# Graph attention layer on one core: exponents and the index row read from PSUM, a later merge, more banks for the last node blocks, node weights fetched during the first turns

### What does this kernel compute?

```python
q = (feat @ Wq.T + bq).reshape(n, H, HD)
k = (feat @ Wk.T + bk).reshape(n, H, HD)
v = (feat @ Wv.T + bv).reshape(n, H, HD)
score = jnp.einsum('ehd,ehd->eh', q[edge_dst], k[edge_src])
score = jnp.clip(score / math.sqrt(HD), -10.0, 10.0)
ex = jnp.exp(score - smax[edge_dst])
alpha = ex / segment_sum(ex, edge_dst)[edge_dst]
wv = segment_sum(alpha[:, :, None] * v[edge_src], edge_dst).reshape(n, C)
x = feat + wv @ Wp.T + bp
h = _layernorm(x, ln_g, ln_b)
h = gelu(h @ W1.T + b1, approximate=False) @ W2.T + b2
return _layernorm(feat + (x + h))
```

### Which lines change?

- `exponent` writes its result twice: to `bank5` (columns from 264) and, as before, to `ev`, where `sums` needs it. `weight` reads the copy in `bank5`. Row 0..31, which `onehots` compares with, is also copied to `bank5` once and read there.
- Since TensorE writes `bank5` in `merge`, waits are added: `merge` waits for the weighting, `weight` for the next batch's exponents and in odd slots for the copy of the sums, `exponent` for the merge three batches back, `onehots` for exponents. TensorE issues `q_rows` ahead of `merge`; VectorE issues `onehots` ahead of `weight`. The copy and the store of a pair's sums move from even to odd steps, the load of node sums from step 1 to step 2.
- The node weights are fetched in turns 0 and 1 in pieces, and the biases are split in turn 0, where they were awaited ahead of all turns; the query weights and bias rows are fetched after the fourth unit of the first stage.
- The last two superblocks use the four banks of `quad` and `bank4`; GELU with its bias is taken from PSUM directly, an eighth at a time; the last output is computed, normalised and stored in two halves.

```diff
+EX_COL = ACC
+IOTA_COL = EX_COL + 2 * TILES * H
 # SyncE, before the turns
-            for w, wT, k in ((wp_sb, wpT, KC), (w1_sb, w1T, KC), (w2_sb, w2T, FC)):
-                sp.dma_start(w[:].rearrange("p (k n) -> p k n", k=k),
-                             wT.rearrange("(k p) n -> p k n", p=P)).then_inc(s_w3, 16)
...
 # SyncE, edges(turn)
-                    if i % 2 == 0 and exists((n - 4) // 2 if isinstance(n, int) else n, PAIRS):
+                    if i % 2 == 1 and exists(4 * turn + i // 2 - 2, PAIRS):
                         store_sums(4 * turn + i // 2 - 2, (i // 2 + 2) % 4)
+                    if isinstance(turn, int):
+                        load_weights(turn, i)
-                    if i == 1 and exists(turn - 1, SUPERBLOCKS):
+                    if i == 2 and exists(turn - 1, SUPERBLOCKS):
                         load_node_sums(turn - 1)
...
+            def load_weights(turn, i):
+                if (turn, i) == (0, 5):
+                    sp.dma_start(wp_sb[:] ...).then_inc(s_wp, 16)
+                if (turn, i) in ((0, 7), (1, 1)):
+                    k = turn
+                    sp.dma_start(w1_sb[:, k * HIDDEN:(k + 1) * HIDDEN], w1T[k * P:(k + 1) * P, :]).then_inc(s_w1, 16)
+                if (turn, i) in ((1, 3), (1, 5)):
+                    ...                                   # one half of w2
...
 # TensorE
             def merge(n, slot, p):
                 half = slot % 2
+                if exists(n + 1, BATCHES):
+                    pe.wait_ge(s_ev, n + 2)
...
+                    if exists(n + 1, BATCHES):
+                        q_rows(n + 1, (i + 1) % SLOTS, 2 * turn + (i + 1) // 4 + 1)
                     if exists(n - 3, BATCHES):
                         merge(n - 3, (i - 3) % SLOTS, 4 * turn + (i - 3) // 2)
-                    if exists(n + 1, BATCHES):
-                        q_rows(n + 1, (i + 1) % SLOTS, 2 * turn + (i + 1) // 4 + 1)
...
-            pe.wait_ge(s_w3, 16 * 7)
-            pe.wait_ge(s_bias, 2)
+            pe.wait_ge(s_wq, 16)
             pe.wait_ge(s_chk, 11)
...
             # the last superblock, after its hidden rows
+            for a, bank in enumerate((bank5, bank6)):
+                rows = bank[:, 0:C]
+                bias_matmul(rows, 2 * C)
+                for f in range(FC):
+                    if a == 0:
+                        pe.wait_ge(f_tail, FC + f + 1)
+                    done = nc.tensor.matmul(rows, hid[:, f, a * P:(a + 1) * P], w2_sb[:, f * C:(f + 1) * C],
+                                            start=False, stop=(f == FC - 1))
+                done.then_inc(f_f2, 1)
 # ScalarE
             def exponent(n, slot):
                 act.wait_ge(s_clip, n + 1)
+                if exists(n - 3, BATCHES):
+                    act.wait_ge(s_mrg, n - 2)
                 if exists(n - 4, BATCHES):
                     act.wait_ge(s_part, n - 3)
+                first = EX_COL + slot % 2 * TILES * H
+                nc.scalar.activation(bank5[:, first:first + TILES * H], clipped[:, slot % 2], ACT.Exp, scale=SCALE)
                 nc.scalar.activation(ev[:, slot % 4, :, C:ACC], ...)
...
+            def last_gelus(s):
+                act.wait_ge(f_f2, s)
+                for f in range(FC):
+                    act.wait_ge(f_f1, 4 * s + f // 2 + 1)
+                    nc.scalar.activation(hid[:, f], quad[:, (2, 3, 0, 1)[f // 2], f % 2 * SB:(f % 2 + 1) * SB],
+                                         ACT.Gelu, bias=b1_sb[:, f:f + 1]).then_inc(f_tail, 1)
...
-                    if i % 2 == 0:
+                    if i % 2 == 1:
                         p = 4 * turn + i // 2 - 2
                         if exists(p, PAIRS):
                             copy_sums(p, (i // 2 + 2) % 4)
 # VectorE
             def onehots(p, slot):
+                if exists(p - 3, PAIRS):
+                    dve.wait_ge(s_exp, 2 * p - 4)
...
-                                        iota_row[:, 0:WIN].unsqueeze(1).broadcast_to([P, PAIR_TILES, WIN]),
+                                        bank5[:, IOTA_COL:IOTA_COL + WIN].unsqueeze(1)
+                                        .broadcast_to([P, PAIR_TILES, WIN]),
...
-            def weight(n, slot):
-                dve.wait_ge(s_exp, n + 1)
+            def weight(n, slot, p):
+                dve.wait_ge(s_exp, n + 2 if exists(n + 1, BATCHES) else n + 1)
+                if slot % 2 == 1 and exists(p - 1, PAIRS):
+                    dve.wait_ge(s_accc, p)
+                first = EX_COL + slot % 2 * TILES * H
                 nc.vector.tensor_tensor(ev[:, slot % 4, :, 0:C].rearrange("p i (h d) -> p i h d", d=HD),
                                         kv[:, slot, :, C:2 * C].rearrange("p i (h d) -> p i h d", d=HD),
-                                        ev[:, slot % 4, :, C:ACC].unsqueeze(3).broadcast_to([P, TILES, H, HD]),
+                                        bank5[:, first:first + TILES * H].rearrange("p (i h) -> p i h", h=H)
+                                        .unsqueeze(3).broadcast_to([P, TILES, H, HD]),
                                         ALU.mult).then_inc(s_ev, 1)
```

More of the change, by code:

```diff
@@ L159, in gnn_program @@
         s_bq = sem("qkv_biases_in")
-        s_w3 = sem("node_weights_in")
+        s_wq = sem("q_weights_in")
+        s_rows = sem("node_rows_in")
+        s_wp = sem("out_weights_in")
+        s_w1 = sem("ffn1_weights_in")
+        s_w2 = sem("ffn2_weights_in")
         s_wqkv = sem("qkv_weight_parts")
@@ L181, in gnn_program @@
         s_kv = [sem(f"kv_in{t}") for t in range(SLOTS)]
+        s_iota = sem("iota_in_psum")
         s_oh = sem("onehots_ready")
@@ L217, in gnn_program @@
         f_gelu = sem("gelu_done")
+        f_tail = sem("last_gelus_done")
         f_f2 = sem("ffn2_done")
@@ L305, in divide_sums, with wv_transposes, copy_wvT @@
                                            rden[:].unsqueeze(3).broadcast_to([P, 2, H, HD]), ALU.mult)
-        def wv_transposes():
+        def wv_transposes(bank=bank6):
             for a in range(2):
                 for k in range(KC):
-                    last = nc.tensor.transpose(bank6[:, (a * KC + k) * P:(a * KC + k + 1) * P],
+                    last = nc.tensor.transpose(bank[:, (a * KC + k) * P:(a * KC + k + 1) * P],
                                                wv[:, a, k * P:(k + 1) * P], ident[:])
             return last
-        def copy_wvT():
-            return nc.scalar.activation(wvT[:], bank6[:], ACT.Copy)
+        def copy_wvT(bank=bank6):
+            return nc.scalar.activation(wvT[:], bank[:], ACT.Copy)
         def bias_matmul(rows, col):
-            nc.tensor.matmul(rows, one_row[:], bias_hi[:, col:col + 2 * C], start=True, stop=False)
-            nc.tensor.matmul(rows, one_row[:], bias_lo[:, col:col + 2 * C], start=False, stop=False)
+            cols = slice(col, col + rows.shape[1])
+            nc.tensor.matmul(rows, one_row[:], bias_hi[:, cols], start=True, stop=False)
+            nc.tensor.matmul(rows, one_row[:], bias_lo[:, cols], start=False, stop=False)
         def out_projection():
@@ L347, in scale_hT, with ffn1_pair @@
             return last
-        def ffn1_pair(pair):
+        def ffn1_pair(pair, bank=bank7):
             for j in range(2):
@@ L352, in ffn1_pair @@
                 for k in range(KC):
-                    last = nc.tensor.matmul(bank7[:, j * SB:(j + 1) * SB],
+                    last = nc.tensor.matmul(bank[:, j * SB:(j + 1) * SB],
                                             w1_sb[:, k * HIDDEN + f * P:k * HIDDEN + (f + 1) * P],
@@ L356, in ffn1_pair, with bias_pair @@
             return last
-        def bias_pair(pair):
+        def bias_pair(pair, bank=bank7):
             for j in range(2):
                 f = 2 * pair + j
-                last = nc.scalar.activation(hid[:, f], bank7[:, j * SB:(j + 1) * SB], ACT.Identity,
+                last = nc.scalar.activation(hid[:, f], bank[:, j * SB:(j + 1) * SB], ACT.Identity,
                                             bias=b1_sb[:, f:f + 1])
@@ L366, in gelu_hidden, with ffn2_part @@
             return nc.scalar.activation(hid[:], hid[:], ACT.Gelu)
-        def ffn2_part(fs):
+        def ffn2_part(fs, bank=bank6):
             if fs[0] == 0:
-                bias_matmul(bank6[:], 2 * C)
+                bias_matmul(bank[:], 2 * C)
             for f in fs:
                 for a in range(2):
-                    last = nc.tensor.matmul(bank6[:, a * C:(a + 1) * C], hid[:, f, a * P:(a + 1) * P],
+                    last = nc.tensor.matmul(bank[:, a * C:(a + 1) * C], hid[:, f, a * P:(a + 1) * P],
                                             w2_sb[:, f * C:(f + 1) * C], start=False,
@@ L376, in ffn2_part, with output_sum @@
             return last
-        def output_sum():
-            return nc.vector.tensor_tensor(z[:], bank6[:].rearrange("p (a c) -> p a c", c=C), xx[:], ALU.add)
+        def output_sum(bank=bank6):
```

(157 more changed lines are left out.)

19 lines of the change are left out of this document (12 added, 7 removed).

### Where does the old version spend its time?

The page is one execution under the profiler, slowest core; times in us unless marked ns, Lnnn a source line. Parts: engine busy times, 40 slices in busy tenths (PEclk is TensorE's granted clock), DMA queues, the critical chain, the costliest instruction groups (busy, mean ns, idle before and its releaser), DMA issues. The chain is left out here.

```text
span 1836.2 us, 26209 instructions
## 1 busy us (share of the span) xinstructions
PE 1173.2 (64%) x6559; PEld 777.4 (42%) x6559; DVE 1025.2 (56%) x1813; ACT 405.2 (22%) x964; POOL 819.8 (45%) x806
## 2 busy tenths in 40 slices
PE   7916547476576475576576577657666657657676
PEld 6702325254344353344344344434444434434454
DVE  6716466376366465476365376546556647547532
ACT  2101012122212122222212212212221222222231
POOL 0064553553544544645454456463474454455200
PEclk9956678788788797797788798888888879779897
DMA  6885654554654644655554556474475565555310
GB/s 214 273 260 147 189 165 145 172 162 138 184 146 143 195 144 138 203 154 169 162 163 144 177 160 197 141 209 151 128 219 154 150 186 157 148 180 162 105 29 19
DMA packets 167651, 297.49 MB, mean 162 GB/s; under 512 B 37207, under 2 KB 110261, under 8 KB 167606
## 3 DMA queue, kind: packets, MB, share of 16 engines
q0 software_dynamic: 62720, 205.57, 37.8%
q1 hardware_dynamic: 104886, 91.41, 16.4%
HBM read 261.73 MB, written 35.13 MB: 162 GB/s over the span
## 5 line engine op out<-in xcount | busy, mean ns | idle before, releaser
L292 POOL DMA_INDIRECT kv<-kv_rows,src_sb x784 | 816.3, 1041 | 890.4 <-DMA src_sb<-edge_src 505.6
L1130 DVE TENSOR_TENSOR prod<-kv,quad 128x1024 f32<-128x1024 f32 x196 | 238.3, 1216 | 437.7 <-remote 286.1
L353 PE MATMUL bank<-hT,w_sb 128*128 128x256 f32 x800 | 260.8, 482 | 310.3 <-issue 176.5
L353 PEld LDWEIGHTS bank<-hT,w_sb 128*128 128x128 f32 x800 | 181.1, 238 | 381.3 <-issue 249.3
L902 ACT ACTIVATE staged<-bank 128x392 f32<-128x392 f32 (+2 forms) x200 | 98.0, 490 | 998.5 <-issue 777.1
L1149 DVE TENSOR_TENSOR ev<-kv,ev 128x1024 f32<-128x1024 f32 x196 | 239.1, 1220 | 0.2 <-ACT ev L908 0.2
L1137 DVE TENSOR_REDUCE score<-prod 128x32 f32<-128x1024 f32 x196 | 237.1, 1210 | 0.1
L373 PE MATMUL bank<-w_sb,hid 128*128 128x256 f32 x800 | 192.6, 391 | 0.0
L318 PE MATMUL bank<-bias_hi,one_row 1*128 1x512 f32 x50 | 30.6, 613 | 232.1 <-ACT wvT L315 198.4
L722 PE MATMUL quad<-qwin,staged 32*128 32x256 f32 x1568 | 148.0, 448 | 32.6 <-issue 22.4
L373 PEld LDWEIGHTS bank<-w_sb,hid 128*128 128x128 f32 x800 | 149.0, 193 | 37.0 <-issue 18.8
(11 more groups left out here) (93 smaller groups left out, 1094.4 us busy)
## 6 DMA issues: line engine op xcount, KB each, us to landing
qwin<-q_rows SPq DMA_DIRECT2D x784, 32.0 KB
kv_rows<-kv_out SPq DMA_DIRECT2D x25, 512.0 KB, 3.1
kv<-kv_rows,src_sb POOLq DMA_INDIRECT x784
agg_rows<-acc_sb SPq DMA_DIRECT2D x98, 82.5 KB
xT_sb<-xT SPq DMA_DIRECT2D x25, 256.0 KB, 3.9
agg_in<-agg_rows SPq DMA_DIRECT2D x24, 264.0 KB
xq_sb<-xT SPq DMA_DIRECT2D x24, 256.0 KB
q_rows<-q_next SPq DMA_DIRECT2D x24, 256.0 KB
```

The source lines that it names most:

```text
L292: return nc.gpsimd.indirect_dma_start(out=rows, out_offset=None, in_=kv_dram, in_offset=bass.IndirectOffsetOnAxis(ap=index, axis=0))
L353: last = nc.tensor.matmul(bank7[:, j * SB:(j + 1) * SB], w1_sb[:, k * HIDDEN + f * P:k * HIDDEN + (f + 1) * P], hT[:, k], start=(k == 0), ...
L1130: nc.vector.tensor_tensor(prod[:, slot % 2].rearrange("p (i c) -> p i c", c=C), kv[:, slot, :, 0:C], quad[:, :, 0:C], ALU.mult).then_inc(s ...
```

### How long did it take before?

| what | value |
|---|---|
| median of 3 runs | 1839.53 us (1809.57 to 1849.04) |
| profiled execution, its own time | 1838.0 us |
| its span | 1836.2 us |
| PE matmul busy | 1173.2 us (64%) |
| DVE busy | 1025.2 us (56%) |
| GpSimd busy | 819.8 us (45%) |
| ACT busy | 405.2 us (22%) |
| granted TensorE clock, mean | 0.817 |
| DMA, share of 16 engines: gathers (q0) / the rest (q1) | 37.8% / 16.4% |

### What happened to the run time?

The edit cost 18.5% of the run time.

The changed kernel is slower by nearly a fifth: 2157.48 us median of 10 runs (2149.81 to 2161.79), beside 1827.53 us (1808.06 to 1849.51) of the kernel before in the same comparison. The ratio is 1.1854, 95% interval 1.181 to 1.190. The profiled execution after spans 2151.2 us, that of before 1836.2 us. Medians here are of all runs, while ratios compare only the fast ones of two states in which an execution can fall, so a ratio can differ by up to 1% from the quotient of the medians beside it.

What follows compares the result with a forecast made beforehand. No engine is busy throughout the edge stage; each half turn is a gather burst plus the steps behind it. Savings of 20 + 15 + 5 = 40 us off 1839.5 were forecast as 1798 us, range 1750 to 1842.

Steps and rivals of the forecast that it cites:

- Whatever shortens the burst should pay: Edge stage: each half turn is a burst of sixteen gathers plus the steps behind it; shortening the burst should pay.
- stretched gathers: Edge stage: one weighting operand in PSUM mostly removes stretching, 75 us of GpSimd work; a quarter, 20 us, reaches the end.
- The waits that tighten the order: Edge loop, strongest rival: weighting's waits and delayed merge add 0.3 us to each of 196 steps, 1860 us; slower: 0.07.
- The second exponent: ScalarE in the edge stage: writing the exponent twice costs about 0.2 us a batch, off the path.
- The stores of sums moved by half a pair: Edge loop: moving the stores of sums by half a pair is roughly neutral.
- The end, 15 us by more banks and output in halves: Last feed-forward passes: four banks, GELU read from PSUM and output by halves should save about 15 us.
- The head, 5 us by later fetches of weights and biases: Kernel start: bias parts wait until 109.1; without those transfers 5 us, as the second batch waits for gathers anyway.

### Why was the prediction wrong?

The prediction was 1798 us, range 1750 to 1842, with a chance of 0.07 for slower. Measured: 2157.48 us, ratio 1.185 to the kernel before.

**The main cause.** The kernel lost the overlap of arithmetic with gathers. A half turn is a train of sixteen gathers and the steps behind it. In the changed kernel the train goes out unbroken, one gather each 1.25 us, and within its first 8 us TensorE's semaphore increments begin to come late and SyncE's 20 ns instructions take 0.7 us, until about 3 us behind the last gather. Two parts of the change make this costly. With the operands in PSUM, VectorE's weighting and one-hot compare no longer hold GpSimd up, and late signals become more frequent (294 of TensorE's 1007 increments over 10 us late instead of 126). And the added waits leave VectorE little that it can do before that point. All 42 half turns counted take about 41 us, where 26 of 42 took under 36.

Each part does it nearly alone. With every new wait kept and the operands back in SBUF (gathers of 1027 ns), the kernel took 1.128 times the time of before. With the old waits and the weighting replaced by a shorter product with a constant, which does not slow the gathers (965 ns instead of 1047), it took 1.120 times. The whole change took 1.155 times in the same kind of comparison, 2162.39 us. A further kernel shows what they have in common: with the whole change in place and only a pause of GpSimd between groups of four gathers, until their rows have landed, it took 1773.24 us, 0.943 times the time of before. What in the chip holds the signals up was not found, nor whether the pause helps by the rate of issues or by the lighter load of the DMA engines; the trace shows when the signals are late, not where they sit.

**"Whatever shortens the burst should pay": the first step that failed.** The prediction saw that rows seem to land only when a train is over, and took the train as a length to be cut. Its stretched gathers were counted as 75 us of loss, a quarter of it on the path. The first half was right: 784 gathers went from 816.3 to 743.5 us. But what moved is how much else runs beside the train. VectorE's work inside trains fell from 527 to 357 us in the first comparison, and GpSimd's wait for the next sources rose from 505.6 to 964.4 us. By this reading the stretches of 2 us were pauses in which the others came through. With GpSimd paused between groups of four gathers the gain does come: the change then took 1773.24 us and the old edge loop, with the same pauses, 1842.34 us, 69 us more. The sum itself, 1839.5 less 40, gives 1799.5 and not 1798, which changes nothing.

The Trainium skill's page "SBUF — State Buffer", section "Who interferes with whom", says that a VectorE instruction with two SBUF inputs contends with a GpSimd instruction that reads SBUF. The trace agrees: gathers average 1041 ns with two SBUF inputs in the weighting and 948 ns with one. That explains the quicker gathers; what they are worth is decided by the runs, and while the train is unbroken they cost time.

**The waits that tighten the order: the second step that failed, a term left out of the sum.** The prediction named them as its strongest rival, 0.3 us at each of 196 steps and 1860 us in the end, and counted nothing for them. The kind was right, the size was not, and with them alone most of the loss is there. With the operands back in SBUF and every new wait kept, the kernel took 1.128 times the time of before (2117.5 us beside 2162.39 of the whole change); the weighting's wait for the next batch's exponents alone took 1.066. The second exponent itself was priced rightly (212 ns at the median), but it was not off the path once the weighting waited for it. A cost per step was the wrong measure: a wait early in the train takes away work that would have run beside it (VectorE's time inside trains is 413 us with all waits and SBUF operands, 527 us before), and a half turn goes from about 29 to 41 us. With paused gathers the same waits cost nothing that shows: 0.943 for the change, 0.980 for the old edge loop.

**The stores of sums moved by half a pair, "roughly neutral": right.** Alone, copies and stores in odd steps measured 0.999, interval 0.995 to 1.004.

**The end, 15 us by more banks and output in halves: right.** From the start of the last weighting to the end of the span the kernel before took 87.1 us (1749.15 to 1836.2), the changed one 69.3 us (2081.90 to 2151.2), 17.8 us less.

**The head, 5 us by later fetches of weights and biases: not seen.** The first products start at 101.74 us instead of 112.19, but the fourth half turn's gathers at 178.89 instead of 178.09: the lead is gone by then. With the old edge loop under the new head and end the total was 1.001, interval 0.995 to 1.007, so that not even the 18 us of the end are visible in it; the kernels with a mixture of long and short half turns spread over some 40 to 70 us from run to run, and where those microseconds went was not settled.

PSUM operands with the old waits, the remaining corner, were not tried, as nothing would then order TensorE's writes to bank 5 and the reads of the exponents there; so the share of the PSUM operands without the waits is known only through the kernel with the constant.

### What carries over to other kernels?

Where an engine that issues transfers is idle half of the time, making its issues quicker need not gain anything, and an unbroken train of them can cost more than it saves: look at what the other engines get done while the train runs, not at the train's length. When engines resume together just behind a train of gathers and the profile puts their wait down to "remote", try a pause between groups of issues first; it is one line. And price an added wait by the overlap it removes in the stretch that sets the period, since a wait there can turn a period of 29 us into one of 41.

### What did the runs show of the hardware?

- While GpSimd issues gathers back to back (0.95 us each, 0.30 us between), TensorE's increments due at 1074.6 to 1078.1 us were recorded at 1089.07 to 1089.33, and SyncE's register instructions, 18 to 152 ns at the median behind the train, took 0.69 to 0.71 us. The bytes did not pile up: by the packets of the trace, from 0.8 to 1.9 gathers were issued and not yet moved at the odd microseconds of a train, as a mean over trains. The 16 DMA engines were busy for 0.73 to 0.79 of the time in it.
- A gather that starts with an all-SBUF weighting took 2.03 us instead of 0.95. With one SBUF operand and a constant the gathers averaged 965 ns, and that product with a constant, 128x1024, took 0.69 us instead of 1.22.
- Pauses of about 3.6 us (median) between groups of four gathers let the same 297.49 MB move in less time: the profile's mean over the span was 138 GB/s without them and 168 GB/s with them.
